# Second layer norm's statistics taken block by block, and the first one's normalization cut from 1024 to 512 columns

## What was changed

The statistics of each 512-column block are taken right behind that block's eviction, on DVE, into a buffer with room for all 32 blocks; at the end of the tile only the four aggregations are left. To hold that buffer, nt is halved, and the first layer norm's subtract and multiply go by 512 columns, 32 pairs for a tile where there were 16 pairs of 1024. Within the loop over the groups the eviction is now written behind the convolution chunk, where it stood ahead of it.

```diff
-        bnbuf = sb("bnbuf", [128, 48], F32)
+        bnb4 = sb("bnb4", [128, 192], F32)
...
-        nt = sb("nt", [128, 1024], BF16)
+        nt = sb("nt", [128, 512], BF16)
...
-        def ln2_stats(pend):
+        def ln2_aggr(pend):
             tp, fV, fS = pend
             sy.waits("V", [fV, fS])
             for tb in range(4):
-                base = tb * D4
-                for kq in range(8):
-                    vch(V.bn_stats, bnbuf[:, kq * 6:(kq + 1) * 6],
-                        scr16[:, base + kq * 512: base + (kq + 1) * 512])
-                vch(V.bn_aggr, bnagg4[:, 2 * tb:2 * tb + 2], bnbuf[:, :])
+                vch(V.bn_aggr, bnagg4[:, 2 * tb:2 * tb + 2], bnb4[:, tb * 48:(tb + 1) * 48])
...
-            for cq in range(16):
-                cs = slice(cq * 1024, (cq + 1) * 1024)
-                vch(V.tensor_sub, nt[:, :], rb[:, cs], mB4)
-                tnq = vch(V.tensor_mul, rb[:, cs], nt[:, :], sigB4)
+            for it in range(NCH):
+                cs = slice(it * TT, (it + 1) * TT)
+                vch(V.tensor_sub, nt[:, :], rb[:, cs], mB[:, :])
+                tnq = vch(V.tensor_mul, rb[:, cs], nt[:, :], sigB[:, :])
                 sy.waits("T", [tnq])
-                for it in range(2 * cq, 2 * cq + 2):
-                    mm = T.matmul(ps[6][0:36, 0:512], catb[:, it * 36:(it + 1) * 36],
...
+                mm = T.matmul(ps[6][0:36, 0:512], catb[:, it * 36:(it + 1) * 36],
...
                     bank_w[bi] = sy.inc("T", lm)
-                    dst = scr16[:, tb * D4 + os * 512: tb * D4 + (os + 1) * 512]
-                    if (os + tb) % 2 == 0:
-                        sy.waits("V", [bank_w[bi], scr_tb.get(tb)])
-                        ev = vch(V.tensor_copy, dst, ps[bi][0:128, 0:512])
-                    else:
-                        sy.waits("S", [bank_w[bi], scr_tb.get(tb)])
-                        ev = sch(S.copy, dst, ps[bi][0:128, 0:512])
-                    bank_r[bi] = ev
                     if t + 1 < ntile:
                         if gidx == 1:
                             conv_state[0] = conv_gen(t + 1, [sy.tok("T"), sy.tok("S"), sy.tok("V")])
                         if gidx % 2 == 1:
                             conv_pump()
...
+                    dst = scr16[:, tb * D4 + os * 512: tb * D4 + (os + 1) * 512]
+                    if (os + tb) % 2 == 0:
+                        sy.waits("V", [bank_w[bi], scr_tb.get(tb)])
+                        ev = vch(V.tensor_copy, dst, ps[bi][0:128, 0:512])
+                    else:
+                        sy.waits("S", [bank_w[bi], scr_tb.get(tb)])
+                        ev = sch(S.copy, dst, ps[bi][0:128, 0:512])
+                    bank_r[bi] = ev
+                    sy.waits("V", [ev])
+                    vch(V.bn_stats, bnb4[:, tb * 48 + os * 6: tb * 48 + (os + 1) * 6], dst)
```

More of the change, by code:

```diff
@@ L859, in build_nc @@
         for t in range(ntile):
-            t_vc2 = ln2_stats(ln2_pend) if ln2_pend else None
+            t_vc2 = ln2_aggr(ln2_pend) if ln2_pend else None
             if t == 0:
@@ L905, in build_nc @@
             sy.waits("V", [t_sigB, t_s1, t_s2, t_convS])
-            mB4 = AP(mB[:, :].tensor, 0, [[512, 128], [0, 2], [1, 512]])
-            sigB4 = AP(sigB[:, :].tensor, 0, [[512, 128], [0, 2], [1, 512]])
             sy.waits("T", [bank_r[6], tk_cat, bank_r.get(5), bank_w.get(("wdma", 0))])
-            for cq in range(16):
-                cs = slice(cq * 1024, (cq + 1) * 1024)
-                vch(V.tensor_sub, nt[:, :], rb[:, cs], mB4)
-                tnq = vch(V.tensor_mul, rb[:, cs], nt[:, :], sigB4)
+            for it in range(NCH):
+                cs = slice(it * TT, (it + 1) * TT)
+                vch(V.tensor_sub, nt[:, :], rb[:, cs], mB[:, :])
+                tnq = vch(V.tensor_mul, rb[:, cs], nt[:, :], sigB[:, :])
                 sy.waits("T", [tnq])
-                for it in range(2 * cq, 2 * cq + 2):
-                    mm = T.matmul(ps[6][0:36, 0:512], catb[:, it * 36:(it + 1) * 36],
-                                  rb[:, it * TT:(it + 1) * TT], start=(it == 0), stop=(it == NCH - 1))
-                    T.matmul(ps[5][0:128, 0:512], rb[:, it * TT: it * TT + 128],
-                             wtb[0][:, it * 512:(it + 1) * 512], start=(it == 0), stop=False)
+                mm = T.matmul(ps[6][0:36, 0:512], catb[:, it * 36:(it + 1) * 36],
+                              rb[:, it * TT:(it + 1) * TT], start=(it == 0), stop=(it == NCH - 1))
+                T.matmul(ps[5][0:128, 0:512], rb[:, it * TT: it * TT + 128],
+                         wtb[0][:, it * 512:(it + 1) * 512], start=(it == 0), stop=False)
             t_pj = sy.inc("T", mm)
@@ L1001, in build_nc @@
             ln2_pend = (t, sy.tok("V"), sy.tok("S"))
-        t_vc2 = ln2_stats(ln2_pend)
+        t_vc2 = ln2_aggr(ln2_pend)
         t_sc2 = ln2_scal(t_vc2)
```

## What the kernel has to compute

```python
x = L0_attn_u                                  # (2, 8192, 4096)
x = _layernorm(x + s4_convolution(x), axis=-1) # state-space convolution along the 4096 features, plus D*u
x = _layernorm(x + ffn(x), axis=-1)

def ffn(x, W, b, A, Bm, Wr):
    base_out = jnp.einsum('bsi,oi->bso', x, W) + b           # 4096 x 4096
    gates = jax.nn.softmax(jnp.einsum('bsi,ei->bse', x, Wr), axis=-1)
    proj_r = jnp.einsum('bsi,eri->bser', x, A)               # 4 experts of rank 8
    lora_out = jnp.einsum('bser,eor->bseo', proj_r, Bm)
    lora_mix = jnp.einsum('bse,bseo->bso', gates * 2.0, lora_out)
    return base_out + lora_mix
```

## Baseline

| what | value |
|---|---|
| time, median of two runs | 1995.06 us (1991.71 to 1998.4) |
| profiled execution, its own time | 2011.22 us |
| its span, slowest core | 2010.2 us |
| spans of the 8 cores | 1972.1 to 2010.2 us |
| granted TensorE clock, mean by core | 0.855 to 0.875 of full speed |
| PE busy | 1343.5 us, 67% |
| DVE busy | 582.2 us, 29% |
| ACT busy | 266.0 us, 13% |
| share of the chain that ended last | PE 53%, DMA 18%, DVE 17%, issue 5% |

### Its profile

The page is one execution under the profiler, slowest core; times in us unless marked ns, Lnnn a source line. Parts: engine busy times, 40 slices in busy tenths (PEclk is TensorE's granted clock), DMA queues, the critical chain, the costliest instruction groups (busy, mean ns, idle before and its releaser), DMA issues.

```text
span 2010.2 us, 16053 instructions; the slowest of 8 cores (1972.1 to 2010.2 us)
## 1 busy us (share of the span) xinstructions
PE 1343.5 (67%) x5620; PEld 555.1 (28%) x5620; DVE 582.2 (29%) x1116; ACT 266.0 (13%) x450; POOL 75.1 (4%) x114
## 2 busy tenths in 40 slices
PE   0054540269958687384999992849999564999940
PEld 0023520013423232121334440214444111444410
DVE  2332100653111112653212226532212563000053
ACT  0010031221202111001111221012222100000000
POOL 3000010000000000000000000000000000000000
PEclk9999996679979798676889995869999776999975
DMA  4000059420999998413443434143443304334204
GB/s 89 0 11 5 1 64 193 127 42 8 192 181 187 183 186 219 105 37 131 144 130 106 169 106 105 68 153 122 153 136 137 117 0 159 135 127 169 85 0 167
DMA packets 83638, 223.65 MB, mean 111 GB/s; under 512 B 12341, under 2 KB 62629, under 8 KB 79206
## 3 DMA queue, kind: packets, MB, share of 16 engines
q0 software_dynamic: 60032, 154.88, 33.4%
q1 hardware_dynamic: 23526, 67.74, 9.8%
HBM read 206.90 MB, written 67.43 MB: 136 GB/s over the span
## 4 chain that ended last, share of the span: by engine, by line
PE 53%; DMA 18%; DVE 17%; issue 5%; ACT 3%; another core or an unknown queue 2%; DVEq 1%; POOL 1%; SPq 0%; ACTq 0%; POOLq 0%
PE ps L959 39%; DMA wtb<-WT 8%; DMA o<-outf 7%; DVE bnbuf L105 4%; DVE nt L105 2%; DVE r1x L105 2%; DVE outf L105 2%; PE ps L963 2%; PE ps L966 1%; DVE accS L105 1%; DVEq L53 1%; DMA uTb<-uT 1%; PE ps L745 1%; PE ps L282 1%
## 5 line engine op out<-in xcount | busy, mean ns | idle before, releaser
L959 PE MATMUL ps<-wtb,r1x 128*128 128x512 bf16 x3968 | 923.5, 393 | 151.2 <-DVE scr L105 151.2
L959 PEld LDWEIGHTS ps<-wtb,r1x 128*128 128x128 bf16 x3968 | 392.5, 101 | 670.5 <-issue 283.5
L105 DVE CAST scr<-ps 128x512 bf16<-128x512 f32 x64 | 44.3, 692 | 434.5 <-PE ps L966 431.0
L105 DVE TENSOR_TENSOR accS<-accS,r1x 128x512 f32<-128x512 f32 x128 | 88.7, 693 | 274.1 <-ACT r1x L110 264.2
L110 ACT CAST scr<-ps 128x512 bf16<-128x512 f32 x64 | 37.5, 586 | 830.6 <-PE ps L966 746.3
L105 DVE TENSOR_SCALAR outf<-scr,bnagg,sigcol 128x512 f32<-128x512 bf16 x128 | 70.0, 547 | 118.8 <-DMA o<-outf 115.1
L745 PE MATMUL ps<-carry,pstat 128*128 128x512 bf16 x64 | 26.3, 412 | 109.1 <-DMA uTb<-uT 79.8
L105 DVE TENSOR_TENSOR accQ<-accQ,uTb 128x512 f32<-128x512 f32 x128 | 88.7, 693 | 18.4 <-DVE accS L105 11.6
L105 DVE BATCH_NORM_STATS2 bnbuf<-scr 128x6 f32<-128x512 bf16 x128 | 88.8, 694 | 13.9 <-DVE bnbuf L105 0.5
L105 DVE TENSOR_TENSOR wtb<-wtb,eyeb 128x128 bf16<-128x128 bf16 x32 | 7.2, 225 | 269.0 <-DMA wtb<-WT 266.5
L110 ACT ACTIVATE uTb<-r1x 128x512 bf16<-128x512 bf16 x128 | 80.7, 630 | 11.7
(11 more groups left out here) (536 smaller groups left out, 744.7 us busy)
## 6 DMA issues: line engine op xcount, KB each, us to landing
wtb<-wscr POOLq DMA_DIRECT2D x24, 4096.0 KB, 15.7
wtb<-WT POOLq DMA_DIRECT2D x8, 4096.0 KB, 39.1
wscr<-wtb SPq DMA_DIRECT2D x8, 4096.0 KB, 17.3
o<-outf SPq DMA_DIRECT2D x128, 256.0 KB, 2.2
uTb<-uT POOLq DMA_DIRECT2D x16, 1024.0 KB, 11.9
g<-cvb_re POOLq DMA_DIRECT2D x1, 1024.0 KB, 5.2
g<-cvb_im POOLq DMA_DIRECT2D x1, 1024.0 KB, 9.4
bmt<-BmTd POOLq DMA_DIRECT2D x32, 32.0 KB, 15.7
```

What stands on the lines that cost most here:

```text
L105: t = sy.inc("V", fn(*a, **kw))
L959: T.matmul(ps[bi][0:128, 0:512], rb[:, it * TT + tb * 128: it * TT + (tb + 1) * 128], wtb[par][:, it * 512:(it + 1) * 512], start=(it == 0 ...
```

## On the chip

The kernel now needs 3.6% less time.

The changed kernel took 1923.65 us (median of 11 runs) beside 1995.64 us for the kernel before (median of 10); the ratio is 0.9635, with a 95% interval of 0.9601 to 0.9669. That is 73 us less (66 to 80), where 51 had been forecast.

A forecast was written before the change was run, and what follows sets the result against it. PE's matmul groups were taken to set the pace within a tile, DVE's serial work at tile ends and in the first norm. 96 less 33 less 12, some 51 us gained, gives 1944 us, 1918 to 1968 in 8 of 10 cases.

The forecast's parts named there:

- The main cause: Tile ends: 32 statistics leave DVE's chain, 25.5 us a tile; 1.6 us comes back; net 24 us four times, 96 gained.
- The price of the narrow first norm: First layer norm: 64 instructions of 0.53 us replace 32 of 0.8; 8 us lost four times, 33 us.
- The strongest rival: First layer norm: 512-column bf16 instructions take 694 ns; 102 us lost in place of 33, 2013 us; no separate chance given.
- The step that failed: First tile, three odd slices: held-up eviction stands behind one statistic and four convolution sums, about 4 us each; 12 us lost.
- the two large terms: Tile ends: 96 us gained by moving the statistics; first layer norm: 33 us lost by narrower instructions.

## Afterwards

### Why the prediction was right in sign and 20 us too small

**The main cause: the statistics left the chain, and that was right.** The forecast was 24 us for each of four tiles, 96 us. The traces give 71.9 us over the three tile boundaries and 24.8 us at the end, 96.7 us: behind the last convolution sum of a tile the chain now has 3.8 us of DVE work, where 27.3 us of statistics and aggregations stood. They cost nothing in their new place: DVE's statistics still take 88.9 us in all, and the loops of tiles two to four took 852.4 us against 853.5. With the statistics and the order changed and the first norm left at 1024 columns, the kernel took 0.9481 of the time before (0.9417 to 0.9546). With the eviction ahead of the convolution chunk again as well, so that little but the place of the statistics differs, it took 0.9481 too (0.9400 to 0.9562), some 104 us less. The last eviction and its statistic cost nothing at the boundary: put ahead of the last sums they left it as long (65.9 us for three against 66.4), as PE's own sums take as long beside them.

**The price of the narrow first norm was right too.** The forecast was 425 ns for an instruction of 512 columns, worked out from 225 ns for 128 and 692 ns for 1024, and 33 us in all. It measured 425 ns and 32 us (138.3 to 170.3 us over four tiles). Put alone into the kernel before, the cut cost 36 us (23 to 49); taken back alone, it returned 31 us (about 16 to 45). The strongest rival, 694 ns for 512 bf16 columns as in the statistic, was wrong: the subtract and the multiply took 0.52 ns for each further column, while the statistic takes 694 ns for 512.

The Trainium skill, "VectorE: DVE Perf Modes", section "The TRN2 errata — SBUF-src ops pay a fixed extra latency per instruction", gives (N+151)/0.96 ns for an fp32 tensor_tensor of N columns; as an estimate with two 16-bit columns a cycle that makes 424 ns at 512 and 691 ns at 1024. The trace agrees, with 425 and 692 ns.

**The step that failed: 12 us lost in the first tile.** It said that an eviction held up until weights land now stands 4 us later in three slices, and that the end moves with it. No such loss is seen: the loop of the first tile became 14.7 us shorter in the first pair of traces. The first half holds: in the trace the eviction went from 1.4 to 5.6 us behind the start of the identity adds, and PE resumed 4.2 us later. The second half doesn't: the next weight transfer had been issued before that (635.21 us, PE resumed at 641.64), so its landing doesn't depend on this eviction; PE did three groups and then stood still until it landed, 11.73 us where it had been 17.93. The delay was taken out of that wait. The prediction read the first wait of PE and not the next one. Moving the eviction and the statistic back ahead of the convolution chunk, with the wide norm, gave a loop of 347.8 us beside 346.0, not one 12 us shorter (the times, 0.9481 both, are too wide apart in their intervals to tell). Moving the eviction alone, in the kernel before, cost 8 us on the slowest core (1 to 15) and 3.7 by the median of the eight cores' spans (-1 to 8), 2.6 of them at the tile boundaries; a few microseconds in the first tile are not excluded, 12 are not borne out.

**What is left.** In place of 12 us more, the first tile's loop is shorter: 338.2 to 323.5 us in the first pair of traces; on one chip 342.1 us before, 337.6 with the norm wide and the rest changed, 328.0 with the whole change. Four traces with the narrow norm lie at 323.5 to 328.0, seven with the wide one at 336 to 348. It is in the waits for weights that the time is missing: on that chip three of them add to 137.8, 135.5 and 126.1 us. How the narrow norm does this stays open. Norm and loop of the first tile together took 377.5, 373.0 and 371.5 us there, so the 8 us which the narrow norm costs in the first tile were made up before its loop ended. The cost of about 8 us then counts in three tiles rather than four. The narrow norm alone, in the kernel before, fits that by the median of the eight cores' spans, 24.6 us longer (18 to 31); the slowest core, which is the metric, was 36 us slower (23 to 49), and how much of the gain reaches it isn't settled.

The terms by the traces, 97 less 32 plus 15, make 80 us, from one execution of each kernel; the median time moved by 73 (66 to 80). That 1923.65 us lies within the range of 1918 to 1968 is owed to the two large terms, which were right; the sum fell some 22 us short, and the term for the first tile, 12 us lost where the traces have 15 gained, accounts for it.

**A rival that the traces exclude: TensorE's clock.** Its mean over a core rose from 0.855-0.875 to 0.890-0.896 of full speed. But the mean counts idle stretches, and the time taken out was idle time of PE: in this window of the kernel before, during the last statistics, PE did nothing and its granted clock (the column behind POOL's) was 0.50, the lower of its levels, 1.2 GHz.

```profile
core 2: us, PE busy (x) PEld busy (x) DVE busy (x) ACT busy (x) POOL busy (x), PEclk, DMA share, GB/s
1936.00:1960.00 24.00, 0.00 (x0) 0.00 (x0) 20.32 (x32) 0.30 (x2) 0.00 (x0) 0.50 0.00 0
```

Where PE works at its pace, in the loops of tiles two to four, nothing was gained (853.5 and 852.4 us).

### What to carry to other kernels

Work that an engine does in one block between two stages is worth its full length once it is spread over a stage in which that engine waits: here 97 us for statistics whose busy time didn't change. What makes room for it has its own price: halving a buffer doubled the number of short DVE instructions, each with about 0.16 us that doesn't shrink with its columns (an estimate from 225 ns at 128 columns and 0.52 ns for each further one) and 0.1 us of gap, and cost a third of the gain in its stage; computing in place needed no buffer and kept that third (0.9481 of the time before against 0.9635). The Trainium skill advises in "VectorE: DVE Perf Modes", section "Rules for kernel authors", to keep the number of chained operations down; the 425 ns beside 692 for half the columns agree. Before a delay is put into a sum, look at the next wait of the engine that suffers it: if that wait ends with something already under way, it swallows the delay, as far as the wait is longer: here 4.2 us went into a wait of 17.93.

### What the runs showed of the hardware

A batch-norm statistic of 512 bf16 columns takes 694 ns, as long as a subtract of 1024 bf16 columns (692 ns); a subtract of 512 takes 425 ns.

The transfers of a first-tile weight slice, at a full share of the DMA engines, ran at different rates in kernels that issue the same ones. On one chip, in the stretch of the second held-up transfer, this is the whole change:

```profile
638.00:681.00 43.00, 26.14 (x110) 10.69 (x110) 10.60 (x18) 5.53 (x10) 2.23 (x2) 0.85 1.01 196
```

and this the kernel that differs from it in the wide norm alone:

```profile
636.00:681.00 45.00, 25.89 (x108) 10.69 (x110) 10.60 (x18) 5.14 (x9) 1.94 (x2) 0.84 1.00 187
```

The columns are those of the window above; the last two are the DMA share and GB/s, on the slowest core of each trace. A full share of busy engines doesn't fix the rate: 196 against 187 GB/s. What does isn't shown.
